# Four pieces of VectorE's work in a recurrence given to GpSimd

### What does this kernel compute?

```python
def step(carry, kv):
    num, den, mx = carry
    ck, cv = kv
    max_out = jnp.maximum(mx, ck + tf)
    e1 = jnp.exp(mx - max_out)
    e2 = jnp.exp(ck + tf - max_out)
    out = (e1 * num + e2 * cv) / (e1 * den + e2)
    max_st = jnp.maximum(mx + td, ck)
    e1s = jnp.exp(mx + td - max_st)
    e2s = jnp.exp(ck - max_st)
    return ((e1s * num + e2s * cv, e1s * den + e2s, max_st), out)
...
r = jax.nn.sigmoid(r_in @ Wr)
rwkv = _wkv(time_decay, time_first, k, v)
return r * rwkv @ Wo
...
for j in range(D_CONV):
    xc = xc + conv_w[None, :, j, None] * xp[:, :, j:j + Lq]
```

### What does the change do?

Four pieces of work go from VectorE (`dve`) to GpSimd (`pool`). The key's exponent `ksb - mx` and the output's difference are made in a new `exponents(c)` at the head of GpSimd's turn; the difference no longer adds the time-first column, which is put into the bias of ScalarE's Relu (`der[:, DTT]`, computed once). The product with the receptance, `(thr + 1)`, moves from the reciprocal on VectorE to the numerator on GpSimd, as two instructions. The four products of the convolution's weights move to GpSimd's turn 1. GpSimd's first product of a chunk now waits for the exponential and the value instead of for VectorE's denominator.

```diff
-            der = sb("der", [P, 9], F32, st)
-            DTD, DOM, DRI, DRK, DSS, DTOP, DEXP = 0, 1, 4, 5, 6, 7, 8
+            der = sb("der", [P, 10], F32, st)
+            DTD, DOM, DRI, DRK, DSS, DTOP, DEXP, DTT = 0, 1, 4, 5, 6, 7, 8, 9
...
                 def output_exps(c):
                     act.wait_ge(dif_ready, c + 1)
-                    act.activation(expo[:, 2, :], dif[:, :], ACT.Relu, scale=-1.0, bias=der[:, DTOP:DTOP + 1]).then_inc(relu_ready, 1)
+                    act.activation(expo[:, 2, :], dif[:, :], ACT.Relu, scale=-1.0, bias=der[:, DTT:DTT + 1]).then_inc(relu_ready, 1)
...
                 def attended(c):
 
-                    pool.wait_ge(denominator, c + 1)
+                    pool.wait_ge(exp_out, c + 1)
+                    pool.wait_ge(v_copied, c + 1)
                     after(pool, wo_done, c)
                     pool.tensor_tensor(ta[:, :], expo[:, 2, :], vsb[:, :], ALU.mult).then_inc(numer_product, 1)
-                    pool.wait_ge(numer_product, c + 1)
-                    pool.tensor_tensor(pair(ta[:, :]), pair(ta[:, :]), prev(num, c), ALU.add).then_inc(numerator, 1)
+                    pool.wait_ge(r_copied, c + 1)
+                    pool.tensor_scalar(thr[:, :], thr[:, :], 1.0, 1.0, ALU.add, ALU.mult).then_inc(received, 1)
+                    pool.wait_ge(numer_product, 2 * c + 1)
+                    pool.wait_ge(scans_done, 2 * BATCH * (c + 1))
+                    pool.tensor_tensor(pair(ta[:, :]), pair(ta[:, :]), prev(num, c), ALU.add).then_inc(numer_product, 1)
+                    pool.wait_ge(received, c + 1)
+                    pool.wait_ge(numer_product, 2 * c + 2)
+                    pool.tensor_tensor(ta[:, :], ta[:, :], thr[:, :], ALU.mult).then_inc(numerator, 1)
+
+                def exponents(c):
+
+                    pool.wait_ge(mx_ready, BATCH * (c + 1))
+                    after(pool, scans_done, 2 * BATCH * c)
+                    pool.tensor_tensor(pair(expo[:, 1, :]), pair(ksb[:, :]), cur(mx, c), ALU.subtract).then_inc(key_expo, 1)
+                    after(pool, relu_ready, c)
+                    pool.tensor_tensor(pair(dif[:, :]), pair(ksb[:, :]), prev(mx, c), ALU.subtract).then_inc(dif_ready, 1)
+
+                def conv_weights():
+
+                    pool.wait_ge(b_in, 3 * 16)
+                    pool.wait_ge(q_in, 4 * 16)
+                    for tap in range(TAPS):
+                        pool.tensor_tensor(wconv[:, tap, :], wb[:, W_IN:W_IN + INNER],
+                                           bconv[:, tap * INNER:(tap + 1) * INNER], ALU.mult).then_inc(conv_mixed, 1)
 
                 def one(c):
+                    if valid(c):
+                        exponents(c)
                     if valid(c - 1):
                         pool.wait_ge(var1, c)
                         after(pool, x1_ready, TILES * (c - 1))
                         factors(norms[0], rstd1)
+                    if c == 1:
+                        conv_weights()
                     if valid(c):
                         attended(c)
...
-                def conv_weights():
-
-                    for tap in range(TAPS):
-                        dve.tensor_tensor(wconv[:, tap, :], wb[:, W_IN:W_IN + INNER],
-                                          bconv[:, tap * INNER:(tap + 1) * INNER], ALU.mult).then_inc(conv_mixed, 1)
...
                     dve.scalar_tensor_tensor(pair(expo[:, 0, :]), prev(mx, c), der[:, DTD:DTD + 1], cur(mx, c), ALU.add, ALU.subtract).then_inc(decay_expo, 1)
-                    dve.tensor_tensor(pair(expo[:, 1, :]), pair(ksb[:, :]), cur(mx, c), ALU.subtract).then_inc(key_expo, 1)
-                    dve.scalar_tensor_tensor(pair(dif[:, :]), pair(ksb[:, :]), vec[:, V_TF:V_TF + 1], prev(mx, c), ALU.add, ALU.subtract).then_inc(dif_ready, 1)
...
                 def output_end(c):
                     rec.wait()
-                    dve.wait_ge(r_copied, c + 1)
-                    rec.link(dve.scalar_tensor_tensor(dn[:, :], thr[:, :], 1.0, dn[:, :], ALU.add, ALU.mult))
                     dve.wait_ge(numerator, c + 1)
                     dve.tensor_tensor(rwkv[:, :], ta[:, :], dn[:, :], ALU.mult).then_inc(rwkv_ready, 1)
...
                 dve.wait_ge(decay_exp, 1)
+                s.go(dve.tensor_scalar(der[:, DTT:DTT + 1], vec[:, V_TF:V_TF + 1], -1.0, RATIO_TOP, ALU.mult, ALU.add))
                 s.link(dve.tensor_scalar(der[:, DTD:DTD + 1], der[:, DTD:DTD + 1], -1.0, None, ALU.mult))
```

More of the change, by code:

```diff
@@ L522, in two_layers @@
             numerator = sem("numerator")
+            received = sem("received")
             rwkv_ready = sem("rwkv_ready")
@@ L905, in first_pool @@
                 pool.tensor_tensor(normB[3][:, :], normB[2][:, :], neghalf[:, :], ALU.pow).then_inc(b_rstd, 1)
-            REC, MID, END = 3, 13, 10
+            REC, MID, END = 2, 13, 10
             def first_dve(dve):
@@ L1030, in one @@
                         output_end(c)
-                        conv_weights()
                     elif valid(c):
```

### What did one profiled run look like?

The page is one execution under the profiler, slowest core; times in us unless marked ns, Lnnn a source line. Parts: engine busy times, 40 slices in busy tenths (PEclk is TensorE's granted clock), DMA queues, the critical chain, the costliest instruction groups (busy, mean ns, idle before and its releaser), DMA issues.

```text
span 427.9 us, 4423 instructions
## 1 busy us (share of the span) xinstructions
PE 399.2 (93%) x1507; PEld 219.1 (51%) x1507; DVE 329.0 (77%) x673; ACT 194.6 (45%) x321; POOL 35.0 (8%) x50
## 2 busy tenths in 40 slices
PE   8985988899999999899999998999999999999993
PEld 4342666677956485354655443334544433443372
DVE  3899999998955995969988898698645862374586
ACT  3344569553165413446155446263055627334532
POOL 2023323211000000000000000000000000000002
PEclk9999799999999999999999999999999999999997
DMA  6400000040000000000000000000000000000001
GB/s 238 163 0 1 2 1 0 2 159 2 0 2 0 2 0 0 2 0 1 2 1 0 0 2 25 1 0 2 0 0 2 25 1 0 2 0 0 2 0 49
DMA packets 5031, 7.31 MB, mean 17 GB/s; under 512 B 913, under 2 KB 3858, under 8 KB 4882
## 3 DMA queue, kind: packets, MB, share of 16 engines
q1 hardware_dynamic: 4176, 5.13, 3.5%
q10 hardware_dynamic: 834, 1.91, 1.3%
HBM read 5.99 MB, written 1.05 MB: 16 GB/s over the span
## 4 chain that ended last, share of the span: by engine, by line
PE 66%; DVE 23%; ACT 6%; issue 2%; DMA 1%; POOL 1%; POOLq 0%; DVEq 0%; SPq 0%; ACTq 0%
PE ring L1386 23%; PE ring L1366 7%; PE ring L1381 4%; PE bankA L198 4%; DVE e2v L968 3%; PE ring L1368 3%; PE ring L1397 2%; PE bankA L300 2%; PE timebank L300 2%; PE bankA L274 2%; PE specbank L274 2%; DVE hm L1598 2%; PE ring L1411 2%; PE ring L1412 1%; PE ring L1415 1%
## 5 line engine op out<-in xcount | busy, mean ns | idle before, releaser
L1386 PE MATMUL ring<-hm,wc 128*128 128x512 f32 (+1 forms) x252 | 108.6, 581 | 0.0
L1386 PEld LDWEIGHTS ring<-hm,wc 128*128 128x128 f32 x252 | 46.1, 190 | 61.0 <-issue 50.6
L1598 DVE SCALAR_TENSOR_TENSOR hm<-xtm,cst,h 128x512 f32<-128x512 bf16 x48 | 33.1, 744 | 2.8 <-ACT h L1503 2.8
L1517 ACT ACTIVATE gts<-ring 128x512 f32<-128x512 f32 (+1 forms) x18 | 9.9, 550 | 47.2 <-PE ring L1386 47.2
L198 PE MATMUL bankA<-wconv,h2w 128*128 128x256 f32 x128 | 30.0, 380 | 0.0
L1503 ACT ACTIVATE h<-ring,vec 128x512 f32<-128x512 f32 x32 | 21.7, 686 | 17.9 <-PE ring L1368 15.7
L198 PEld LDWEIGHTS bankA<-wconv,h2w 128*128 128x128 f32 x128 | 24.0, 191 | 3.3
L1381 PE MATMUL ring<-hm,wc 64*128 64x512 f32 (+1 forms) x84 | 20.9, 576 | 1.7 <-DVE hm L1598 1.7
L1366 PE MATMUL ring<-zs,wc 128*128 128x512 f32 x40 | 20.7, 600 | 1.9 <-DVE zs L1689 1.9
L1687 DVE SCALAR_TENSOR_TENSOR f2e<-hl,f2e 128x512 f32<-128x512 f32 (+1 forms) x9 | 5.7, 630 | 21.1 <-ACT hl L1548 21.0
L1514 ACT ACT_TABLE_LOAD x8 | 10.3, 1283 | 24.3 <-PE ring L1386 24.3
(11 more groups left out here) (284 smaller groups left out, 818.9 us busy)
## 6 DMA issues: line engine op xcount, KB each, us to landing
wc<-in_w_c SPq DMA_DIRECT2D x1, 1664.0 KB, 7.0
out<-xall SPq DMA_DIRECT2D x8, 128.0 KB, 1.9
cst<-in_const ACTq DMA_DIRECT2D x1, 838.5 KB, 9.0
wc<-in_x_feat SPq DMA_DIRECT2D x1, 768.0 KB, 10.1
wc<-in_k_time ACTq DMA_DIRECT2D x1, 512.0 KB
bconv<-in_bcast SPq DMA_DIRECT2D x1, 512.0 KB, 10.7
wc<-in_x_feat ACTq DMA_DIRECT2D x1, 256.0 KB, 4.0
wa<-in_w_a SPq DMA_DIRECT2D x1, 256.0 KB, 4.0
```

The source lines that it names most:

```text
L1386: ins = pe.matmul(dst[:, at], wc[:, w:w + P], hm[:, seat(j, made + g - 1), at], start=False, stop=(g == PAIRS - 1))
L1517: act.activation(dst[:, slot, at], src[:, at], ACT.Tanh, scale=0.5).then_inc(S["kept"], 1)
L1598: dve.scalar_tensor_tensor(hm[:, seat(j, k), :], picked, cst[:, C_EG + g:C_EG + g + 1], h[:, g, :], ALU.is_equal, ALU.mult).then_inc(S["hm ...
```

### What were the times without the change?

| | before |
|---|---|
| median of 3 runs | 428.61 us (428.53 to 428.91) |
| the profiled execution's own time | 429.78 us |
| its span | 427.9 us |
| TensorE busy | 399.2 us (93%) |
| VectorE busy | 329.0 us (77%) |
| ScalarE busy | 194.6 us (45%) |
| GpSimd busy | 35.0 us (8%) |
| chain that ended last | TensorE 66%, VectorE 23%, ScalarE 6% |

### What was predicted before the run?

VectorE was taken to set the pace of four chunks until about 84 us, TensorE behind that. Sum: 428.6 - 2.95 (gain) + 0.3 (ScalarE, chunk 3) + 0.4 (GpSimd's queue) = 426.3 us, range 424.9 to 428.3.

### Faster or slower?

The edit cost 1.6% of the run time.

| | before | after |
|---|---|---|
| median | 428.73 us (428.53 to 428.91, 4 runs) | 436.41 us (434.27 to 436.62, 4 runs) |
| ratio | | 1.0163, 95% interval 1.0143 to 1.0184 |
| the profiled execution's own time | 429.78 us | 434.27 us |
| its span | 427.9 us | 432.5 us |

A forecast was written before the change was run, and what follows sets the result against it.

The forecast's parts named there:

- the price of working at once: All chunks: GpSimd's longer queue, working beside VectorE's two-operand instructions, was charged 0.4 us, as an estimate.
- The gain between chunks 0 and 1: VectorE between chunks 0 and 1: receptance multiply 0.7 us, weights 1.35 and shorter exponent-to-scans stretch 0.9, together 2.95 us gained.
- The third: Decay exponent to the scans' first product: 3.42 us becomes 2.5 us with gaps, giving 0.9 us more.
- That later chunks gain nothing: After chunk 1: less VectorE work only becomes a wait behind the rounding; chunk 2's scans wait for GpSimd and ScalarE.
- The loss of chunk 3 behind ScalarE: Chunk 3: GpSimd's subtraction queues behind the variance factors and costs ScalarE 0.3 us.
- The way to the other side: GpSimd and VectorE slow each other; exponents and numerator 1 to 1.5 us late per chunk, 430.5 us; chance of slower 0.13.

### Why was the prediction wrong?

**The main cause.** The kernel got slower, 436.41 us against 428.73, because most of VectorE's instructions in this stage are held, that is, take longer, while an instruction of GpSimd is under way. Beside GpSimd's work a VectorE scan of 0.73 us takes 1.76, the decay exponent of 0.75 takes 1.68, a rounding step of 0.43 takes 1.37. These holds add up to 9.0 us in the stretches that set the pace, against 3.4 us of removed instructions that were worth something there (0.69 and 1.42 in chunk 0, 1.27 in chunk 1). VectorE enters the next stage 4.86 us late in the profiled execution, which began its first chunk 1.11 us early for no reason of the change: the stage itself is 5.97 us longer (0.27 and 0.09 of it behind ScalarE). What shows that it is the collision and not the handing over: the kernel before, with the numerator's product begun early and scratch work of these sizes added to GpSimd, which nobody waits for, took 442.32 us against 428.75, and with the early product alone 433.33; so some 9 us came from work without a reader, and in the kernel with the scratch work VectorE waited for GpSimd nowhere in its first 90 us. The Trainium skill has a rule for it, in "SBUF — State Buffer", section "Who interferes with whom": GpSimd's SBUF ports are VectorE's second pair, and a VectorE instruction with two SBUF inputs contends with a GpSimd instruction that reads SBUF. By the same section a VectorE instruction in a two-port mode, which `tensor_scalar` can enter, contends too, and the pair is locked for a whole instruction while the other engine is blocked. The traces agree: scans, two-input products and tensor_scalars were held, by up to 1.04 us; the reciprocal, with one SBUF input, took 3.35 us with GpSimd beside it, and the statistics read from PSUM kept 0.88 us.

**The step that failed: the price of working at once.** The forecast of 426.3 us charged 0.4 us for GpSimd's longer queue beside VectorE, with no row behind the figure. The holds on the path were 3.87 us in chunk 0, 0.93 + 0.43 + 0.28 + 1.78 in chunk 1, 0.82 in chunk 2 and 0.88 in chunk 3, together 9.0 us. The trace before could have warned: the same factors of 128x4 on GpSimd took 1.39 us beside VectorE's scans (45.85) and 1.02 beside a product that reads PSUM:

```profile
84.47 1.02 POOL L871 TENSOR_TENSOR rstdA<-veA,neghalf 128x4 f32<-128x4 f32 x1 [7.50 <-DVE veA L155]
```

**The step left out: the earlier start.** The sum gave no price to the numerator's product waiting for the exponential in place of the denominator. Before, GpSimd's two instructions lay wholly under the reciprocal. With only the early start in the kernel before, the time was 433.33 us, 1.0% more. With the early start and the receptance product, and nothing else, it was 435.00 us against 428.75. So the numerator's part alone makes most of the loss. With the late start put back into the changed kernel it took 434.59 us, by the medians 1.8 us better (the intervals overlap a little; in the traces the stage is only 0.43 us shorter) and still slow, since the four instructions need 4.4 us and the reciprocal covers 3.35.

**The gain between chunks 0 and 1.** The forecast was 2.95 us: 0.7 from the receptance, 1.35 from the weights, 0.9 from the two subtractions. The first two were real as removed work (the maxima of chunk 1 come 2.07 us nearer to the denominator's add of chunk 0). The third was 0.34 us: GpSimd's subtraction held the decay exponent by 0.93. With only the weights moved the time was 428.86 us against 428.79; GpSimd's four products, 4.1 us long, ran beside a scan and an add of chunk 1 that were held by 0.43 and 0.55 us; with a gap of 0.51 in front of the add, whose cause is open, the gain was spent. With only the exponents moved it was 428.27 against 428.75, a gain of 0.1%.

**That later chunks gain nothing: right, but they lost.** The forecast said that behind chunk 1 a shorter queue of VectorE only becomes a wait. From the add behind the rounding in chunk 1 to the scans of chunk 2, 7.55 us passed before and 7.55 after, with two subtractions fewer. The multiply less behind the rounding became a wait of 0.82 us for ScalarE's copy in chunk 1, 0.61 in chunk 2 and 0.61 in chunk 3. The loss of chunk 3 behind ScalarE was 0.09 us where 0.3 was forecast; the holds of 0.82 and 0.88 us in chunks 2 and 3 had only the 0.4 us against them.

**The way to the other side** was named: GpSimd and VectorE slow each other, so that exponents and numerator come 1 to 1.5 us late in each chunk, 430.5 us, in a chance of 0.13 for slower. That the two slow each other is what happened. The path was another: VectorE never waited for the numerator, but its own instructions got longer. And the size was too small, as chunks 0 and 1 had 3.9 and 3.4 us of holds.

**What stays open.** The traces explain 5.97 us of the medians' 7.68, once the start is left out. Three of the four executions were 2.1 to 2.4 us longer than the profiled one, with a mean granted clock of TensorE of 0.980 to 0.983 against 0.985. How much of that is the start of the first chunk, which differs by 1.1 us between traces, and where the rest lies, was not shown.

### What carries over to other kernels?

An idle GpSimd is no free VectorE: an instruction of it that reads SBUF can take up to its own length from VectorE (here 22.6 us more of GpSimd's work cost 9.0 us of holds). What lay under the reciprocal cost nothing, and neither did what lay under the statistics read from PSUM (the reciprocal of 3.35 us had room for two instructions, 2.5 us in all, and not for four, 4.4 us in all). A result that is made ready earlier than it is needed can cost time, so look at what the neighbour engine runs at that moment before you loosen a wait. To judge such a move, compare the durations of the same line in the two traces; busy time that doesn't fall after work was taken off is the sign.

### What did the runs show of the hardware?

- A held VectorE instruction is held even when it is tiny: a tensor_scalar of 128x4 that took 0.17 us took 1.02 beside GpSimd's subtraction (52.20 to 53.22 on VectorE, 52.02 to 53.20 on GpSimd).
- Which of the two was let through first can't be read from the recorded starts: the decay exponent is recorded from 28.90 and GpSimd's subtraction from 28.95, and still it was VectorE's that was held (1.68 us for 0.75).
- GpSimd is held as well: the output's difference took 1.63 us beside the held decay exponent and 1.18 in chunk 2.
- GpSimd takes 1.27 us for a product of 128x512 that VectorE does in 0.69, and 0.62 us undisturbed for the tensor_scalar (0.99 to 1.05 when it met VectorE).
